# Loop written out, one joint burst of score matmuls over eight array places, and new step orders in a language model tower

**Profiler page.** How to read it: one execution, slowest core, us unless ns; L and a number is a source line. 1 busy time by engine, 2 the same in 40 slices (tenths; PEclk the granted TensorE clock), 3 DMA queues, 4 the chain that set the end, 5 groups by cost and what they waited for, 6 DMA issues and landing times.

```text
span 592.7 us, 20123 instructions
## 1 busy us (share of the span) xinstructions
PE 542.9 (92%) x7370; PEld 504.3 (85%) x7370; DVE 465.9 (79%) x1120; ACT 401.8 (68%) x1066; POOL 368.2 (62%) x552
## 2 busy tenths in 40 slices
PE   2579999999999988999799997999979999999973
PEld 2468999999999978999699997999979999999863
DVE  3668879888888886888878885789858889888873
ACT  3249787777877773777767785777747877777841
POOL 5467876667766773667756665666646676644330
PEclk9799999999999997999999998999989999999998
DMA  5000001110111011010111101011100111100011
GB/s 166 18 20 21 20 20 38 38 38 29 29 38 30 27 40 35 22 37 20 39 39 37 34 24 39 20 38 37 38 22 20 37 38 38 37 20 20 19 38 35
DMA packets 20989, 20.08 MB, mean 34 GB/s; under 512 B 8740, under 2 KB 18854, under 8 KB 20902
## 3 DMA queue, kind: packets, MB, share of 16 engines
q1 hardware_dynamic: 15782, 10.36, 5.7%
q0 software_dynamic: 5120, 8.43, 5.1%
HBM read 10.39 MB, written 8.39 MB: 32 GB/s over the span
## 4 chain that ended last, share of the span: by engine, by line
PE 74%; DVE 11%; issue 8%; ACT 4%; POOL 2%; DMA 1%; DVEq 1%; POOLq 0%; ACTq 0%
PE ps L774 27%; PE ps L763 20%; PE ps L861 10%; PE ps L880 10%; PE ps L752 7%; ACT v_diag L463 4%; DVE ln_raw L586 2%; DVE out_sb L685 2%; DVE ctx_lo L578 2%; DVE h L612 1%; POOL base L302 1%; DVE scores L636 1%; DMA dom_int<-domain_map,id_sb 1%; DVE ln_stat L591 0%; PE ps L798 0%
## 5 line engine op out<-in xcount | busy, mean ns | idle before, releaser
L463 ACT ACTIVATE v_diag<-ps 32x128 f32<-32x128 f32 x512 | 137.2, 268 | 5.6
L358 POOL TENSOR_TENSOR shifted<-scores,score_max 128x512 f32<-128x512 f32 x64 | 67.1, 1049 | 45.1 <-DVE score_max L642 43.7
L302 POOL DMA_INDIRECT base<-emb_table,id_sb x64 | 66.4, 1038 | 30.3 <-issue 27.7
L410 ACT ACTIVATE xn<-h,ln_shift,ln_rstd 128x256 f32<-128x256 f32 x128 | 69.8, 597 | 7.8 <-POOL ln_shift L333 4.8
L306 POOL DMA_INDIRECT dom_int<-domain_map,id_sb x64 | 60.7, 949 | 19.5 <-issue 19.5
L323 POOL TENSOR_TENSOR ln_var<-ln_stat,eps 128x2 f32<-128x2 f32 x64 | 13.2, 207 | 95.2 <-DVE ln_stat L591 94.3
L880 PE MATMUL ps<-v_diag,probs_t 128*32 128x68 f32 x2048 | 70.3, 304 | 0.0
L861 PE MATMUL ps<-k_slots,q_t 64*32 64x128 f32 x2048 | 69.0, 272 | 0.1
L880 PEld LDWEIGHTS ps<-v_diag,probs_t 128*32 128x32 f32 x2048 | 60.9, 126 | 4.7 <-issue 0.3
L861 PEld LDWEIGHTS ps<-k_slots,q_t 64*32 64x32 f32 x2048 | 51.9, 106 | 11.5 <-issue 7.3
L417 ACT ACTIVATE base_hi<-ps 128x512 fp32r<-128x512 f32 x32 | 19.2, 599 | 59.5 <-PE ps L752 59.5
(11 more groups left out here) (122 smaller groups left out, 1893.3 us busy)
## 6 DMA issues: line engine op xcount, KB each, us to landing
out<-out_sb SPq DMA_DIRECT2D x32, 256.0 KB, 2.2
base<-emb_table,id_sb POOLq DMA_INDIRECT x64
dom_int<-domain_map,id_sb POOLq DMA_INDIRECT x64, 2.3
id_sb<-ids SPq DMA_DIRECT2D x32, 1.0 KB, 1.8
w_exp_sb<-w_exp SPq DMA_DIRECT2D x1, 256.0 KB, 2.8
w_proj_sb<-w_proj SPq DMA_DIRECT2D x1, 256.0 KB, 3.0
wq_sb<-wq SPq DMA_DIRECT2D x1, 256.0 KB, 2.8
wk_sb<-wk SPq DMA_DIRECT2D x1, 256.0 KB, 3.3
```

Source lines behind the costliest of these rows:

```text
L302: pool.indirect_dma_start(base[c.par][:, t, :], None, emb_table, bass.IndirectOffsetOnAxis(id_sb[c.par][:, t:t + 1], 0))\
L358: pool.tensor_tensor(shifted[t][:, :, :], scores[t][:, :, :], score_max[t][:, :].unsqueeze(2).to_broadcast([128, 16, BLOCK]), ALU.subtract ...
L410: last = act.activation(dst[p][:, t, :], src[:, t, :], ACT.Identity, scale=L["rstd"][p][:, t:t + 1], bias=L["shift"][p][:, t:t + 1])
L463: last = act.activation(v_diag[c.par][32 * u:32 * u + 32, :, b, u, 0:D_HEAD, :], ps_v[32 * b:32 * b + 32, :, 64 * u:64 * u + 64] .rearrang ...
```

**Timings so far.**

| | before |
|---|---|
| time, median of 3 | 597.05 us |
| span of the profiled execution | 592.7 us |
| busy: TensorE, VectorE, ScalarE, GpSimd | 542.9, 465.9, 401.8, 368.2 us |
| mean granted clock of TensorE | 0.979 |
| fp32r products (lines 763 and 774), share of the chain that ended last | 27% + 20% |
| context matmuls (line 880), records, mean of one | 2048, 304 ns |
| score matmuls (line 861), records, mean of one | 2048, 272 ns |
| mask of one bank of scores on VectorE (line 636), mean of one | 682 ns |
| maximum of one bank of scores on VectorE (line 642), mean of one | 681 ns |

**Computes.**

```python
base = emb_table[ids]; dom = domain_map[ids]            # token stage
for d in range(8):                                       # 32 features a domain
    h += 0.1 * ((base @ W_exp[d].T) @ W_proj[d].T) * (dom == d)   # h starts as base
xn = layernorm(h)                                        # attention
q, k, v = xn @ Wq.T + bq, xn @ Wk.T + bk, xn @ Wv.T + bv # 16 heads of 16
scores = q @ k.T / (4 * exp(beta)) + bias                # causal, every 4th position
h = h + softmax(scores) @ v @ Wo.T + bo
xn = layernorm(h)                                        # feed forward
logits = xn @ Wg + bg
h = h + (xn @ We + be) * max(softmax(logits))
```

**Change tried.** The hardware loop and the helper that went with it are gone: all 39 steps are written out, with one more lag at the end and the loads of the ids and the gathers one step earlier. The scores of both tiles are one group of 32 matmuls behind the feed-forward product and right ahead of the context. They no longer go to a bank by tile but by the parity of the block j = b % 2, and the column place of a quad of heads is exchanged with its neighbour in odd blocks (`group_of`), so that the matmuls cover two row places times four column places. The diagonal layout of v, its ones and the operand of the context follow this. The orders of all steps change on the four compute engines. The number and the shapes of the matmuls stay. Cut from the diff are the removal of `stand_alone`, the renaming of t to j in the helpers, and the new semaphore `scores_done`, now one for both tiles.

```diff
--- before.py
+++ after.py
@@ -37,48 +37,41 @@
...
-
...
-
-
-    def peeled(n):
+    def __init__(self, k):
+        self.k = k
+        self.par = k % 2
+        self.quad = k % 4
+        self.pair = k // 2
+
+
+IDS_LAG, LAST_LAG = -3, 6
+
+
+def run_steps(step):
+
+    for n in range(-1, N_CHUNK + LAST_LAG):
         step(lambda lag: Chunk(n - lag) if 0 <= n - lag < N_CHUNK else None)
 
-    for n in range(LOOP_FROM):
-        peeled(n)
-    with engine.Fori(0, (LOOP_TO - LOOP_FROM) // 4) as j:
-        for s in range(4):
-            step(lambda lag: Chunk(LOOP_FROM + s - lag, j))
-    for n in range(LOOP_TO, N_CHUNK + LAST_LAG):
-        peeled(n)
+
+def group_of(quad, block):
+
+    return quad ^ (block % 2)
 
 
 def is_first(c):
 
-    return isinstance(c.k, int) and c.k == 0
+    return c.k == 0
 
...
@@ -352,35 +336,35 @@
...
             def step(chunk_of):
+                if (c := chunk_of(3)) is not None:
+                    shift_scores(c, 0)
+                    shift_scores(c, 1)
+                if (c := chunk_of(0)) is not None:
+                    cast_domains(c)
+                if (c := chunk_of(1)) is not None:
+                    layernorm_scalars(0, c)
+                if (c := chunk_of(1)) is not None:
+                    add_output_bias(c)
+                if (c := chunk_of(-1)) is not None:
+                    gather(c)
+                if (c := chunk_of(0)) is not None:
+                    save_expert_lo(c)
                 if (c := chunk_of(4)) is not None:
-                    shift_scores(c, 0)
-                if (c := chunk_of(1)) is not None:
-                    cast_domains(c)
-                if (c := chunk_of(4)) is not None:
-                    add_output_bias(c)
-                    shift_scores(c, 1)
-                if (c := chunk_of(2)) is not None:
-                    layernorm_scalars(0, c)
-                if (c := chunk_of(0)) is not None:
-                    gather(c)
-                if (c := chunk_of(1)) is not None:
-                    save_expert_lo(c)
-                if (c := chunk_of(5)) is not None:
                     layernorm_scalars(1, c)
 
-            run_steps(pool, step)
...
@@ -456,50 +439,51 @@
 
                 act.wait_ge(v_done, c.k + 1)
                 wait_past(act, ctx_done, c.k - 1)
-                if isinstance(c.k, int) and c.k < 2:
+                if c.k < 2:
                     act.wait_ge(v_diag_cleared, 2 * c.k + 2)
                 for b in range(BLOCKS):
                     for u in range(4):
-                        last = act.activation(v_diag[c.par][32 * u:32 * u + 32, :, b, u, 0:D_HEAD, :],
+                        g = group_of(u, b)
+                        last = act.activation(v_diag[c.par][32 * g:32 * g + 32, :, b, u, 0:D_HEAD, :],
                                               ps_v[32 * b:32 * b + 32, :, 64 * u:64 * u + 64]
                                               .rearrange("p t (d i) -> p t d i", i=4), ACT.Copy)
                 last.then_inc(v_saved, 1)
 
-            def exponentials(c, t):
-                act.wait_ge(scores_shifted[t], c.k + 1)
-                wait_past(act, probs_turned[t], c.k)
-                act.activation(probs[t][:, :, :], shifted[t][:, :, :], ACT.Exp).then_inc(exp_done[t], 1)
+            def exponentials(c, j):
+                act.wait_ge(scores_shifted[j], c.k + 1)
+                wait_past(act, probs_turned[j], c.k)
+                act.activation(probs[j][:, :, :], shifted[j][:, :, :], ACT.Exp).then_inc(exp_done[j], 1)
 
             def step(chunk_of):
-                if (c := chunk_of(5)) is not None:
-                    normalise(1, c, h2[c.quad], xn2, xn2_saved, xn2_turned)
                 if (c := chunk_of(2)) is not None:
                     save_k(c)
+                if (c := chunk_of(4)) is not None:
+                    save_hi(c, ps_ctx_t, ctx_hi, ctx_turned, ctx_hi_saved, attn_done)
+                if (c := chunk_of(5)) is not None:
+                    save_hi(c, ps_xn2_t, xn2_hi, xn2_turned, xn2_hi_saved, ffn_done)
                 if (c := chunk_of(0)) is not None:
                     save_hi(c, ps_base_t, base_hi, base_turned, base_hi_saved, expert_done)
-                if (c := chunk_of(4)) is not None:
-                    save_hi(c, ps_ctx_t, ctx_hi, ctx_turned, ctx_hi_saved, attn_done)
+                if (c := chunk_of(3)) is not None:
+                    exponentials(c, 0)
+                    exponentials(c, 1)
                 if (c := chunk_of(0)) is not None:
                     save_domains(c)
                     if is_first(c):
                         round_weights(("wq", "wk", "wv"), (wq_sb, wk_sb, wv_sb), s_qkvw, 16 * 3)
-                if (c := chunk_of(5)) is not None:
-                    save_hi(c, ps_xn2_t, xn2_hi, xn2_turned, xn2_hi_saved, ffn_done)
-                if (c := chunk_of(3)) is not None:
-                    exponentials(c, 0)
-                    exponentials(c, 1)
+                if (c := chunk_of(1)) is not None:
+                    normalise(0, c, h1[c.quad], xn1, xn1_saved, xn1_turned)
                 if (c := chunk_of(2)) is not None:
                     save_q(c)
                 if (c := chunk_of(1)) is not None:
-                    normalise(0, c, h1[c.quad], xn1, xn1_saved, xn1_turned)
+                    save_hi(c, ps_xn1_t, xn1_hi, xn1_turned, xn1_hi_saved, v_done)
                 if (c := chunk_of(0)) is not None:
                     save_expert_hi(c)
-                if (c := chunk_of(1)) is not None:
-                    save_hi(c, ps_xn1_t, xn1_hi, xn1_turned, xn1_hi_saved, v_done)
                 if (c := chunk_of(2)) is not None:
                     save_v_diagonal(c)
                 if (c := chunk_of(5)) is not None:
                     gate_exponentials(c)
+                if (c := chunk_of(4)) is not None:
+                    normalise(1, c, h2[c.quad], xn2, xn2_saved, xn2_turned)
                 if (c := chunk_of(1)) is not None:
                     if is_first(c):
                         round_weights(("wo",), (wo_sb,), s_wof, 16 * 3)
...
@@ -565,8 +549,9 @@
 
                 dve.memset(v_diag[p][:, :, :, :, :, :], 0.0).then_inc(v_diag_cleared, 1)
                 dve.wait_ge(v_diag_cleared, 2 * p + 1)
-                for u in range(4):
-                    last = dve.memset(v_diag[p][32 * u:32 * u + 32, :, :, u, D_HEAD, :], 1.0)
+                for g in range(4):
+                    for b in range(BLOCKS):
+                        last = dve.memset(v_diag[p][32 * g:32 * g + 32, :, b, group_of(g, b), D_HEAD, :], 1.0)
                 last.then_inc(v_diag_cleared, 1)
 
             clear_v_diagonal(0)
...
@@ -623,30 +607,29 @@
 
             def spread_k(c):
                 dve.wait_ge(k_saved, c.k + 1)
-                for t in range(2):
-                    wait_past(dve, scores_done[t], c.k - 1)
+                wait_past(dve, scores_done, c.k - 1)
                 for i in range(4):
                     last = dve.tensor_scalar(k_slots[c.par][:, :, i, :], k_t[c.par][:, :, :],
                                              slot_mask[:, i:i + 1], None, ALU.mult)
                 last.then_inc(k_spread, 1)
 
-            def mask_scores(c, t):
-                dve.wait_ge(scores_done[t], c.k + 1)
-                wait_past(dve, scores_shifted[t], c.k)
-                dve.tensor_tensor(scores[t][:, :, :], ps_scores[t],
+            def mask_scores(c, j):
+                dve.wait_ge(scores_done, c.k + 1)
+                wait_past(dve, scores_shifted[j], c.k)
+                dve.tensor_tensor(scores[j][:, :, :], ps_scores[j],
                                   causal.unsqueeze(1).to_broadcast([128, 16, BLOCK]), ALU.add)\
-                   .then_inc(scores_masked[t], 1)
-
-            def take_max(c, t):
-                dve.wait_ge(scores_masked[t], c.k + 1)
-                dve.tensor_reduce(score_max[t][:, :], scores[t][:, :, :], AX.X, ALU.max)\
-                   .then_inc(max_done[t], 1)
-
-            def turn_probs(c, t):
-
-                dve.wait_ge(exp_done[t], c.k + 1)
+                   .then_inc(scores_masked[j], 1)
+
+            def take_max(c, j):
+                dve.wait_ge(scores_masked[j], c.k + 1)
+                dve.tensor_reduce(score_max[j][:, :], scores[j][:, :, :], AX.X, ALU.max)\
+                   .then_inc(max_done[j], 1)
+
+            def turn_probs(c, j):
+
+                dve.wait_ge(exp_done[j], c.k + 1)
                 wait_past(dve, ctx_done, c.k - 1)
-                dve.transpose(probs_t[c.par][t][:, :, :], probs[t][:, :, :]).then_inc(probs_turned[t], 1)
+                dve.transpose(probs_t[c.par][j][:, :, :], probs[j][:, :, :]).then_inc(probs_turned[j], 1)
 
             def divide_context(c):
 
@@ -687,49 +670,47 @@
                                              ALU.mult, ALU.add).then_inc(out_saved, 1)
 
             def step(chunk_of):
+                if (c := chunk_of(3)) is not None:
+                    mask_scores(c, 0)
```

(139 more changed lines are left out.)

10 lines of the change are left out of this document (2 added, 8 removed).

**Forecast.** TensorE was taken to bound the kernel, VectorE next. From 597 us, 14 us for the loop and 3 us for the joint burst gave 580; a share of the faster place case made it 577 us, range 556 to 590.

**After the run.** Faster: a run takes 2.9% less time than it did.

The kernel after takes 579.17 us, the median of 4 runs (577.73 to 579.83), against 596.55 us before in the same comparison: a ratio of 0.9711, 95% interval 0.9677 to 0.9746, so 17.4 us or 2.9% faster. The prediction was 577 us.

The account below looks back on a forecast made before the run.

Parts of the forecast that it names:

- the loop: Four TensorE holes at the loop's edge, 13.4 us, vanish when written out: about -14 us with the slower first matmuls.
- the eight places: Score matmuls over eight array places: probably little by themselves, since columns do not set the pace.
- the fill: New step orders shift the fill and drain by a few microseconds only.
- the faster case: Place reuse sets the score pace: eight places could halve 2.0 us per chunk; 550 to 560 us, one chance in four.
- The term for the array shape: Joint score burst removes one array-shape change each way: some 0.1 us per chunk, -3 us in all.
- strongest rival: Next key product waits about 0.8 us per step for score banks freed after VectorE masks: about 605 us; slower overall 0.09.

**Why the time was predicted right, and the sum was not.**

The predicted 577 us and the measured 579.17 us agree, but that is luck in good part. The direction was right, and so was the loop as a source of the gain. Three terms of the sum were wrong (the loop, the eight places and the fill), a wait in each step that the sum left out was there, and the errors cancelled.

In numbers, as an estimate from the stretches and runs told below: the loop gave 23.5 us and not 14; the shorter scores gave 0.92 us in each of 32 steps, 29 us and not the 3 us of the faster case's share; a new wait took back 0.81 us a step, 26 us and not 0; the fill took 8 us. That leaves 18 to 19 us of gain, against the measured 17.4 us. The share for the faster case does not follow from the prediction's own numbers either: one chance in four of 550 to 560 us would have put 580 us down to about 574 us, and not to 577 us.

**Main cause: the hardware loop.** The prediction took 14 us for the holes at the loop's edges. With the loop written out and nothing else changed the kernel took 573.06 us, against 596.5 us with it: 23.5 us, more than the 17.4 us of the whole change. The direction and the place were right; the size was wrong, by more than half of the 14 us. The hole is not the whole price. After three of the four holes the granted clock was 0.50, 0.57 and 0.64 in the next 4 us, and the steps that followed took 19.07, 17.85 and 17.83 us instead of 16.3. The steps with the holes cost 15.7 us and the ones behind them 5.9 us, and the other twelve steps of the loop were 0.3 us longer than written-out ones, 3 us more. The cause of these 0.3 us is not shown. The prediction looked at one step behind a hole, the one that ran at full clock (16.31 us), and took it for all four.

The page "Runtime: NRT & Kernel Launch" of the Trainium skill, section "Instruction fetch mechanics", says that a taken branch whose target is not in the fetched window makes the engine wait for a fetch. The holes stand where the loop jumps back and are put down to issue, they are absent once the loop is written out, which fits. The trace agrees further: a block of 16 KB on the instruction queue starts 0.25 to 0.34 us after TensorE has fallen idle at each of the four holes, and that queue moves 70 blocks with the loop and 60 without it. The block takes 1.1 to 1.4 us of the 3.1 to 3.5 us, and no run here separates the fetch from the rest of the jump. The 70 to 76 GB/s of DMA traffic behind the four holes say nothing of it: the windows from 207 to 211 us and from 263.5 to 267.5 us, away from any hole, show 70 GB/s too, the 256 KB of output that every step stores.

**The rest of the change cost about 6 us** (579.2 against 573.1 us). In the profiled executions, 4.5 us apart, it is 8.1 us more from chunk 0 to chunk 4, and 1.6, 1.0 and 0.9 us less over the 27 steps from chunk 4 to chunk 31, behind them and ahead of chunk 0. The prediction expected a gain of 3 us from it, for one change of array shape less per chunk, and 6 us with its share of the faster case. The term for the array shape was about right by itself: the expert product and the way to the next product take 1.40 us instead of 1.50 us.

**The eight places.** The prediction argued: 32 records of 128 columns take 1.01 us and 64 of 68 columns take 2.15 us, so columns do not set the pace, so more places bring nothing. The first half holds. The second does not follow, because the number of places sets the pace. The burst of 64 records takes 1.09 us over eight places and 1.88 us over four, with the same matmuls in the same order. With four places the kernel took 599.98 us against 579.17 us. The prediction gave this case one chance in four; for the burst it was the true one, but the 550 to 560 us that went with it did not come, because of the wait told next. The page "TensorEngine Tiling (Array Packing)" of the Trainium skill, section "Tiling Modes", lists eight tiles of 64x32 and says that different tiles can load weights and multiply in parallel. These two runs agree.

**Where the 0.9 us per step went.** This compares the kernel with only the loop written out to the kernel after, averaged over the steps between 150 and 520 us by the starts of neighbouring groups. The scores fell from 1.01 + 1.01 to 1.10 us, and the stretch from the turn of xn1 to the feed-forward product grew from 0.41 to 1.22 us. That is 0.92 us won and 0.81 us given back. Before, a score burst stood between the expert product and the feed-forward product and covered the 0.9 us that VectorE needs to mask the expert output and free the bank that both products share. Moving that burst uncovered the latency: with it moved ahead of the feed-forward product again the wait was gone. The prediction had this mechanism, a wait of 0.8 us in each step, as its strongest rival, but at the wrong bank: it looked at the score masks and the key product, where the 2.15 us of the context cover the mask. The size it named is the size that was met. It did not make the 605 us that were named with it, because the eight places won as much.

**The limit behind it.** Covering that wait by putting the scores ahead of the feed-forward product gave only 4.0 us (575.2 us), with a step of 16.05 us. Moving the gate's shift on VectorE changed nothing (575.35 us). Moving the key copy ahead of the second normalisation on ScalarE as well gave 0.2 us a step (15.84 us, 572.19 us). My reading is that at 16.05 us the step was no longer set by the sum of TensorE's work but by a ring: expert product, its mask on VectorE, the copies of the expert output and of v on ScalarE, the key copy, the spread of k and the low parts on VectorE, and the next expert product. The last edit shows that the key copy's place on ScalarE takes part. That the ring as a whole set the step was read from the traces, and only one link of it was tested. At 15.84 us TensorE is busy for 199.06 us of 200, and 0.3 us of each step are waits of its weight loads for the second normalisation; what holds the rest stays open. All these orders together end at 572.19 us, where the kernel before with nothing but its loop written out stands at 573.06 us. The 27 steps take 11.4 us less than there (427.8 against 439.2 us), but the first four take 7.0 us more (67.7 against 60.7 us); this kernel still had the bias addition ahead of the gather. Not run was the old order with the loop written out and the eight places, which would tell whether the new orders are worth anything.

**The fill** (the first steps, in which the pipeline is not yet full). The prediction gave it a few microseconds at most. It grew by 8.1 us against the kernel with the loop written out, of which up to 3 us may be the execution's. On GpSimd the bias addition now stands ahead of the gather and of the low part of the expert output; for the first chunk it waits 4.4 us until the bias is there, and TensorE then waits 6.9 us for the low part of the next one. With the bias addition put behind them chunk 4 came 5.1 us earlier, which shows the cause for most of it. The time stayed at 579.27 us, because 4.9 us were lost over the 27 steps. The second layer norm's scalars come later in every step in that order, and ScalarE's wait for them grew from 1.0 to 5.9 us in 200 us; that this is what lengthens the step fits, and was not tested alone.

**What to carry to other kernels.**

Count the price of a hole on TensorE by the starts of the steps around it, the one behind it too: at the lower clock TensorE reads as fully busy while it does less (19 matmul records in 4 us instead of 32 in 3.7 us). When a group of matmuls is moved, look at what latency it was covering where it stood, and look at each PSUM bank that the product before it shares with the one behind it: here a gain of 0.92 us per step came back as a wait of 0.81 us. Before judging what more places of the array bring, multiply the time per record by the number of places in use (1.01 us for 32 records over four places, 126 ns a place, here) and ask whether a place can be used again sooner; that the columns do not set the pace does not settle it. And test a bundle of edits one by one: here one of them, the loop, gave more than the whole.

**What the runs showed of the hardware that I had not expected.**

- A place of the array with small fp32 matmuls took about the same time per record at 68 and at 128 columns. Scores of 128 columns: 29 to 32 ns x 4 places = 118 to 126 ns, and 17 ns x 8 places = 136 ns. Context of 68 columns: 34 ns x 4 places = 134 ns. The weight load of one score record lasts 106 to 107 ns and that of a context record 128 ns (medians in the traces), below these times by 4 to 22%. That the load is what sets them is my reading; no run changed it alone.
- Holes of 3.1 to 3.5 us on TensorE were followed by the lower clock three times out of four. After the hole that ended at 296.28 us the clock was 1.00, after the one that ended at 223.87 us it was 0.50 for the next 4 us.
